# The scatters of three edge sorts: columns written out one by one, or a loop of eight columns with staged copies

**Trace summary.** How to read it: one execution, slowest core, us unless ns; L and a number is a source line. 1 busy time by engine, 2 the same in 40 slices (tenths; PEclk the granted TensorE clock), 3 DMA queues, 4 the chain that set the end, 5 groups by cost and what they waited for, 6 DMA issues and landing times. The chain is left out here.

```text
span 8642.8 us, 87880 instructions
## 1 busy us (share of the span) xinstructions
PE 5683.9 (66%) x24270; PEld 3399.7 (39%) x24271; DVE 3445.3 (40%) x8768; ACT 1826.2 (21%) x3395; POOL 3155.1 (37%) x3306
## 2 busy tenths in 40 slices
PE   6442855239667366559736639729999999955445
PEld 1010311114333233248612315516665666643335
DVE  5550376102566766321099803203332332233312
ACT  0000100001122233012147602202232222211211
POOL 2626164750466766356671060260000000036322
PEclk8575977569777677769879759859999999955568
DMA  2010200102333133036420322202222222100035
GB/s 92 14 28 12 88 1 2 27 25 91 108 108 108 39 98 82 5 118 193 133 46 1 149 45 79 69 14 81 86 90 81 85 86 79 62 8 7 4 123 175
DMA packets 511119, 592.78 MB, mean 69 GB/s; under 512 B 179281, under 2 KB 429852, under 8 KB 510844
## 3 DMA queue, kind: packets, MB, share of 16 engines
q1 hardware_dynamic: 394428, 445.71, 16.3%
q0 software_dynamic: 116416, 143.55, 7.0%
HBM read 398.49 MB, written 187.14 MB: 68 GB/s over the span
## 5 line engine op out<-in xcount | busy, mean ns | idle before, releaser
L2787 PE MATMUL gg_p_all<-gg_edges,gg_tail 128*128 128x384 bf16 (+2 forms) x2700 | 848.4, 315 | 71.8 <-issue 71.7
L2995 DVE SCALAR_TENSOR_TENSOR gg_gates<-gg_into,gg_per_edge,gg_p_all 128x384 f32<-128x384 uint16 (+2 forms) x216 | 123.9, 575 | 1440.9 <-PE gg_p_all L2815 1044.1
L2787 PE MATMUL gg_p_all<-gg_edges,gg_main 128*128 128x384 bf16 (+2 forms) x2700 | 612.3, 315 | 117.0 <-issue 92.1
L2787 PE MATMUL gg_p_all<-gg_edges,nodes 128*128 128x384 bf16 (+2 forms) x2700 | 609.2, 315 | 73.1 <-issue 39.4
L1151 POOL DMA_INDIRECT hs_keys<-kv_table,hgt_key_row x416 | 393.9, 947 | 562.4 <-SPq L133 326.0
L463 POOL DMA_INDIRECT hgt_once<-hgt_words,hgt_place x392 | 396.5, 1012 | 321.0 <-issue 118.2
L463 POOL DMA_INDIRECT hgt_sorted<-hgt_words,hgt_place x392 | 418.5, 1068 | 252.9 <-issue 120.7
L3185 POOL DMA_INDIRECT gs_from_rows<-src_table,gat_src_row x312 | 295.3, 947 | 567.3 <-SPq L133 388.8
L2859 ACT CAST gg_edges<-gg_packed 128x3200 bf16<-128x3200 uint16 x150 | 427.9, 2853 | 220.2 <-DMA gg_packed<-cell_counts 220.2
L2815 PE MATMUL gg_p_all<-gg_message,gg_w 128*128 128x384 f32 (+2 forms) x1296 | 406.1, 462 | 96.3 <-issue 78.4
L1566 PE MATMUL ha_p_sum<-ha_weighted,ha_hot 128*128 128x258 f32 x832 | 320.6, 527 | 180.7 <-DVE ha_weighted L1512 119.3
(11 more groups left out here) (591 smaller groups left out, 11501.0 us busy)
## 6 DMA issues: line engine op xcount, KB each, us to landing
gg_packed<-cell_counts SPq DMA_DIRECT2D x150, 800.0 KB
e_w<-in_L_ffn_W_dram SPq DMA_DIRECT2D x64, 1024.0 KB
kv_table<-hp_kr SPq DMA_DIRECT2D x50, 1024.0 KB
e_w<-in_L_ffn_W_dram SPq DMA_DIRECT2D x56, 512.0 KB
cell_counts<-cell_acc SPq DMA_DIRECT2D x5, 4000.0 KB
row_table<-nodes SPq DMA_DIRECT2D x42, 384.0 KB
row_table<-gg_tail SPq DMA_DIRECT2D x84, 192.0 KB
row_table<-gg_main SPq DMA_DIRECT2D x42, 384.0 KB
```

Source lines behind the costliest of these rows:

```text
L2787: pe.matmul(p_all[:, half, 0:n], part_of(step, t, part)[:, half * P:(half + 1) * P], edges[:, turn % 2, t, 0:n], start=t == 0 and part == ...
```

**Old kernel.**

- median of 3 timed runs: 7146.94 us (7143.3 to 7148.14)
- span of the profiled execution: 8642.8 us
- PE busy in it: 5683.9 us (66%)
- DVE busy: 3445.3 us (40%)
- GpSimd (POOL) busy: 3155.1 us (37%)
- mean granted TensorE clock: 0.785

**Computes.**

```python
x, src, dst, edge_type_8, node_type_4 = _rec_inputs()          # 50000 edges, 3125 nodes
# L0_gnn: typed attention over (dst, etype) segments
seg = dst * r + etype
hmsg = jax.ops.segment_sum(alpha[..., None] * val_e, seg, num_segments=s)
# L0_ffn: top 2 of 8 experts.  L1_gnn: six gated steps
for _ in range(NUM_STEPS):
    h = jnp.maximum(node_feats @ W1.T + b1, 0.0) @ W2.T + b2
    msg = jax.ops.segment_sum(h[src], dst, num_segments=n_nodes)
    gx = msg @ W_ih.T + b_ih
    gh = node_feats @ W_hh.T + b_hh
    ...
# L1_ffn: a router with attention over 32768 edges and loops, then top 2 of 4 experts
agg = jax.ops.segment_sum(msg, dst, num_segments=M).reshape(M, HEADS * NUM_EXPERTS) + b_gat
```

**Change tried.**

`scatter_words` takes over the loop: eight columns per turn, with places and words staged in two halves of four. With a plan, a turn takes one column of each of eight lanes (stride of the lane length), and the loop is cut into one loop per piece of the ranking that it must wait for. `scatter_looped` goes away and its three calls use `scatter_words`. Nothing else changes.

```diff
--- before.py
+++ after.py
@@ -445,36 +445,29 @@
 @phase
 def scatter_words(g, tag, words, place_at, out_dram, since, chunks, plan=None, beside=False):
 
-    scattered = [g.sem(f"{tag}_scattered{b}") for b in range(SLOTS)]
-    block = g.block
-
-    @block.gpsimd
-    def _(pool):
-        ready = 0
-        if beside:
-            pool.wait_ge(plan.padded, 16)
-        for i in range(chunks):
-            c = since + i
-            if plan is not None:
-                c, needs = plan.order[c]
-                if beside and needs > ready:
-                    pool.wait_ge(plan.placed, needs)
-                    ready = needs
-            pool.indirect_dma_start(
-                out=out_dram, out_offset=bass.IndirectOffsetOnAxis(ap=place_at[:, c:c + 1], axis=0),
-                in_=words[:, c:c + 1], in_offset=None).then_inc(scattered[i % SLOTS], 16)
-        for b in range(SLOTS):
-            pool.wait_ge(scattered[b], 16 * cdiv(chunks - b, SLOTS))
-
-
-@phase
-def scatter_looped(g, tag, words, place_at, out_dram, since, chunks):
-
     ctx = g.scope
     at = ctx.enter_context(g.nc.sbuf_tensor(f"{tag}_at", [P, SLOTS], I32))
     what = ctx.enter_context(g.nc.sbuf_tensor(f"{tag}_what", [P, SLOTS], I32))
     staged = g.sem(f"{tag}_staged")
     scattered = [g.sem(f"{tag}_scattered{b}") for b in range(SLOTS)]
+    rounds, ahead_of = chunks // SLOTS, since // SLOTS
+    assert rounds * SLOTS == chunks and ahead_of * SLOTS == since
+    if plan is not None:
+        needs = [plan.order[(ahead_of + i) * SLOTS][1] for i in range(rounds)]
+        starts = [i for i in range(rounds) if i == 0 or needs[i] != needs[i - 1]]
+        spans = [(a, b, needs[a]) for a, b in zip(starts, [*starts[1:], rounds])]
+    else:
+        spans = [(0, rounds, 0)]
+
+    def by_turn(of):
+        pairs = of[:, :].bitcast(U16)
+        if plan is not None:
+            return pairs.rearrange("p (b j w) -> p b j w", b=SLOTS, w=2)
+        return pairs.rearrange("p (j b w) -> p b j w", b=SLOTS, w=2)
+
+    def staging(of):
+        return of[:, :].bitcast(U16).rearrange("p (b o w) -> p b o w", o=1, w=2)
+
     block = g.block
 
     @block.gpsimd
@@ -485,18 +478,28 @@
                 if not first:
                     for b in range(h * HALF, (h + 1) * HALF):
                         pool.wait_ge(scattered[b], i * 16)
-                now = bass.ds(i * SLOTS + (since + h * HALF), HALF)
-                pool.tensor_copy(at[:, half].bitcast(U16), place_at[:, now].bitcast(U16)).then_inc(staged, 1)
-                pool.tensor_copy(what[:, half].bitcast(U16), words[:, now].bitcast(U16)).then_inc(staged, 1)
+                now = bass.ds(i + ahead_of, 1)
+                pool.tensor_copy(staging(at)[:, half, :, :], by_turn(place_at)[:, half, now, :]).then_inc(staged, 1)
+                pool.tensor_copy(staging(what)[:, half, :, :], by_turn(words)[:, half, now, :]).then_inc(staged, 1)
                 gate(pool, g, staged, i * 4 + (h * 2 + 2))
                 for b in range(h * HALF, (h + 1) * HALF):
                     pool.indirect_dma_start(
                         out=out_dram, out_offset=bass.IndirectOffsetOnAxis(ap=at[:, b:b + 1], axis=0),
                         in_=what[:, b:b + 1], in_offset=None).then_inc(scattered[b], 16)
 
-        led(pool, chunks // SLOTS, body)
+        if beside:
+            pool.wait_ge(plan.padded, 16)
+        for a, b, needed in spans:
+            if beside:
+                pool.wait_ge(plan.placed, needed)
+            if a == 0:
+                body(0, True)
+                a = 1
+            if b > a:
+                with pool.Fori(a, b, 1) as i:
+                    body(i, False)
         for b in range(SLOTS):
-            pool.wait_ge(scattered[b], 16 * (chunks // SLOTS))
+            pool.wait_ge(scattered[b], 16 * rounds)
 
 
 def sort_plan(g, e):
@@ -3509,8 +3512,8 @@
                 place_tokens(g, "pl0", picks, places, owners, y, slots, of_y.done)
                 apply_norm(g, of_y, y, y)
         with together(g):
-            scatter_looped(g, "cell_scatter_224", cell.words, cell.place, cell.sorted, 224, cell.raw_chunks - 224)
-            scatter_looped(g, "gat_scatter0_0", gat.words, gat.place, gat.once, 0, 176)
+            scatter_words(g, "cell_scatter_224", cell.words, cell.place, cell.sorted, 224, cell.raw_chunks - 224)
+            scatter_words(g, "gat_scatter0_0", gat.words, gat.place, gat.once, 0, 176)
             routed_experts(g, "e0", slots, made, owners, ins["L0_ffn_W1"], ins["L0_ffn_b1"], ins["L0_ffn_W2"],
                            ins["L0_ffn_b2"], ins["L0_ffn_ln_g"], ins["L0_ffn_ln_b"])
         cell.src_lo, cell.at = scoped(own, "cell_src_lo", [P, cell.chunks]), scoped(own, "cell_at", [P, 2, cell.chunks // 2])
@@ -3521,7 +3524,7 @@
             gather_mixed(g, "mx0", made, places, shares, x, acc)
         with together(g):
             sum_cells(g, cell, acc, picks)
-            scatter_looped(g, "gat_scatter0_176", gat.words, gat.place, gat.once, 176, gat.raw_chunks - 176)
+            scatter_words(g, "gat_scatter0_176", gat.words, gat.place, gat.once, 176, gat.raw_chunks - 176)
             save_nodes(g, x, x_saved, degree, degree_row)
         with together(g):
             rank_edges(g, gat, 1)
```

**Outcome.** The edit cost 1.9% of the run time.

The changed kernel takes 7279.81 us (median of 4 runs, 7276.77 to 7282.29) against 7145.12 us before: a ratio of 1.0189, with a 95% interval of 1.0174 to 1.0203. It is slower by about 135 us. The kernel before, timed again beside the experiments, took 7147.41 and 7146.43 us.

A forecast was written before the change was run, and what follows sets the result against it. GpSimd scatters one column per instruction beside the other engines' independent work, each stage ending at a barrier. About 210 us off for standstill and 60 us on for longer loops gave 150 us less: 7000 us, range 6350 to 7250.

The forecast's parts named there:

- The direction: Whole kernel: 150 us less, 7000 us; faster by over 0.2% with chance 0.60, slower 0.31.
- standstill: Other engines nearly stopped beside written-out scatters: 1000 to 1200 us in the profiled run, 100 to 300 us in timed runs.
- The mechanism: Stages with written-out scatters: GpSimd's long instruction stream starves other engines of their code; a loop fetched once ends that.
- The cost per column: GpSimd scatters: 1.27 us per written-out column, 1.51 us looped with its share of copies, so 0.23 us more.
- What of it lies on the path: Longer loops: 103 us beside projection, perhaps 30 us beside ranking, softmax and update, where GpSimd ends last; 60 us counted.
- The gated graph: Scatters beside the gated graph: the longer loops of its 288 columns are hidden and add nothing.
- The other side that was named: No standstill in timed runs, only slower loops, projection stages end on GpSimd: 7230 us; chance of slower 0.31.

**Why the prediction was wrong.**

The main cause of the result: every scattered column costs GpSimd some 0.21 us more, for two staging copies per four columns and the wait for them, and nearly every early stage ends on GpSimd (in the changed kernel it waits only 4.2 to 11.7 us at their ends, about a barrier), so that this lies on the path. Putting the old form back beside the projection of queries, keys and values alone gave 7232.05 us, putting it back beside ranking, layer norm, softmax and update alone gave 7200.54 us, against 7279.81 us with the change and 7145.12 us without: 48 and 79 of the 135 us. A version that keeps the copies and writes the loop out took 7280.86 us, so it is not the loop; one that keeps loop, copies and scatters and issues every second pair of copies one scatter earlier took 7213.86 us, 66 us less with as much copied, so the wait is a large part of it.

**The direction: failed, at the step from a profile to the timed runs.** The prediction read a standstill of TensorE, VectorE and the DMAs beside written-out scatters, put 100 to 300 us of it into the timed runs, and let the change remove it. None of it is there. The same kernel profiled again had a span of 7149.0 us and TensorE busy for 48.73 us of 50 beside the same scatters; and written-out scatters beside the gated graph alone left TensorE busy for 100 us of 100, at 7285.35 us, no gain and no clear loss against the looped form. The standstill belonged to one disturbed execution. The warning stood on the table: the span of the profile was 1496 us over the timed runs, and those were within 5 us of each other. The prediction saw this, drew most of the conclusion, and still kept a share of the standstill as gain, for which no timed run spoke. Set beside the second profile stage by stage, 1487 of the 1494 us of excess lie beside written-out indirect DMAs, some 1300 of them beside scatters (the prediction had estimated 1000 to 1200 us of standstill there), which left nothing for the timed runs.

**The mechanism: failed for the timed runs, open for the disturbed one.** It was taken that a long instruction stream of GpSimd starves the other engines of their code, and that a looped scatter doesn't. In the disturbed execution the standstill did go with the form: the two long stages beside looped scatters took 524.4 and 507.4 us there against 522.0 and 506.0 undisturbed, while the second projection stage, beside written-out scatters, took 680.8 against 383.8 (each from GpSimd's first instruction to its first of the next stage). But the same long stream of the same kernel brought no standstill in the second profile, whose execution took what the timed ones took, so that the form alone doesn't cause it, and the loop had nothing to remove. Why it happened in that execution, and by what mechanism, no run shows.

**The cost per column: right in kind and nearly in size.** It was forecast as 0.23 us and is 0.21 us (1.265 to 1.47 us in the timeline of the projection).

**What of it lies on the path: mis-sized.** The loop's cost was put at 60 us in all and measured 135. For the 448 columns beside the projection GpSimd's extra was put at 103 us, "on the path only where GpSimd ends last"; the two stages grew by 10.7 and 40.9 us. GpSimd had first to use up its idle time at the end of the first of them, 31.33 us before the change and 8.07 after. For the columns beside ranking and the like, "some 230" columns and perhaps 30 us were assumed. It is 440 columns up to the second projection stage (and 120 beside softmax and update, whose cost does not show), and their stages grew by 8.5 + 13.8 + 4.5 + 42.8 + 8.1 = 77.7 us. They were the larger part, and the count was wrong. That 103 and 30 us add up to the measured loss is chance: the first was too high and the second too low.

**The gated graph: right.** Its 288 columns were forecast as hidden, and writing them out again gave 7285.35 us against 7279.81, no gain.

**The other side that was named** (no standstill in the timed runs, only the slower loops, 7230 us) is what happened, 50 us short, mostly for the same miscount (77.7 us where 30 stood); a slower kernel had been given a chance of 0.31.

One stage grew by more than its columns explain: 168 columns at 0.21 us are 35 us, and the second ranking stage (104 cell columns and 64 of the first edge list) grew by 42.8. There the copies take two to three times as long. The rows are of the changed kernel, the copies of the cell columns in that stage (count, busy us and mean ns), where VectorE is busy for 182 us of 200, and below them those of the second projection stage, where it is busy for a fifth of the time:

```profile
L482 POOL COPY cell_scatter_at<-cell_place 128x8 uint16 x24 | 16.3, 679 | 0.1
L483 POOL COPY cell_scatter_what<-cell_words 128x8 uint16 x24 | 11.7, 488 | 0.0
...
L483 POOL COPY hgt_scatter_what<-hgt_words 128x8 uint16 x66 | 14.8, 224 | 0.0
L482 POOL COPY hgt_scatter_at<-hgt_place 128x8 uint16 x66 | 14.3, 216 | 0.4 <-DMA hgt_sorted<-hgt_scatter_what,hgt_scatter_at 0.2
```

The windows of the whole stage, first the kernel before, then the changed one (busy us of TensorE, its weight loads, VectorE, ScalarE and GpSimd; TensorE's clock, DMA share, GB/s):

```profile
702.00:987.00 285.00, 196.57 (x784) 66.52 (x784) 255.61 (x311) 0.00 (x0) 223.72 (x168) 0.83 0.02 2
```

```profile
740.00:1068.00 328.00, 195.43 (x784) 65.87 (x784) 256.20 (x311) 0.00 (x0) 245.73 (x252) 0.79 0.02 2
```

GpSimd is busy for 22.0 us more, and its 42 pairs of copies are each followed by a wait that is 0.49 us longer than an issue, 20.6 us: together the 42.8 us within the rounding. The 22.0 us are themselves a difference: all copies of the stage take 41.9 us, some 25 more than at 0.20 us each, and the scatters take 206.3 us where they took 223.8. For the scatters too are longer beside VectorE: 1.26 us in the mean for the cell columns before the change, against 1.00 us in the second projection stage. That VectorE's work causes both is argued from these rows, not tried. The Trainium skill ("SBUF — State Buffer", "SBUF: two separate sides") calls the port pair of VectorE and GpSimd "an exclusive lock, not a bandwidth split"; the 0.68 us against 0.22 us agree with that, though no run here separates the port from other causes.

**What to carry to other kernels.**

Compare the profiled span with the timed runs before reading anything from a trace: if it is longer by a fifth and the timed runs agree among themselves, its waits are not theirs, and a second profile is worth more than any reading of the first. In stages that end at a barrier, price a change per stage: a longer engine costs its extra minus its idle time at that barrier, and all of it where it ended last already. A staging copy on the queue that consumes it can cost more by its wait than by its work (here 0.49 us over a plain issue against 0.33 us for two copies); issue it one scatter earlier, into a buffer that is free by then, which won back 66 us here with half of the copies moved, 53 of them in the stages that the change had lengthened.

**What the runs showed of the hardware that was not expected.**

- A tight loop on GpSimd is free here: 7279.81 us looped, 7280.86 us with the turns written out. The Trainium skill ("Runtime: NRT & Kernel Launch", "Instruction fetch mechanics") warns that a taken branch to code outside the fetched window forces a fetch and calls control flow expensive. A loop of eight scatters shows no such cost in these runs; whether its branch leaves the fetched window no run shows.
- Written-out scatters did not slow TensorE: it was busy for 100 us of 100 at clock 1.00 beside them.
- The wait for a copy just issued on GpSimd itself is 0.79 us, more than the two copies' 0.33 us; with one scatter put between, the scatter that needs the copy starts after the usual 0.30 us.
- GpSimd's own instructions are longer where VectorE is busy: a scatter took 1.26 us in the mean beside the ranking of the kernel before and 1.00 us beside the projection, a copy 0.68 us against 0.22 us in the changed kernel.
- One profiled execution was 1496 us longer than the timed ones, with all engines but GpSimd nearly at a standstill in the stages beside written-out indirect DMAs and not beside looped ones, and the same kernel profiled again was not.
